# Sums of squares in four column groups, and an earlier start of the softmax bias, in a Macaron layer kernel

### What does this kernel compute?

```python
x = x + 0.5 * ffn(layernorm(x))
h = layernorm(x)
q, k, v = split_heads(lora_linear(h, W_qkv, b_qkv, A_qkv, B_qkv))   # 16 heads of 64
a = softmax(q @ k.T * 64 ** -0.5)
x = x + lora_linear(merge_heads(a @ v), W_proj, b_proj, A_proj, B_proj)
x = x + 0.5 * ffn(layernorm(x))
```

### What was edited?

Each sum of squares writes four groups of 16 PSUM partitions, at 0, 32, 64 and 96: output p goes to group p mod 4, and the two halves add up in each group. The maximum is taken by four reductions in place of one, over 16 partitions each, into 16 columns per K and per Q in place of four; `bmax` is moved to another place in SBUF. The logarithm and exponential of the bias come on ScalarE behind the copy of V's fifth output of the last block in place of its sixth. The first four score groups wait for 94, 95, 95 and 96 copies, in place of 96 before the first. The turn of the five PSUM banks is counted from the last output in place of from output 37, so that the last three outputs lie in banks 512, 1024 and 1536 in place of other three.

```diff
-BANK = {j: 512 * (j % 4) if j < FIRST else (0, 512, 1024, 1536, 3072)[(j - FIRST) % 5] for j in range(24 * NQB)}
+BANK = {j: 512 * (j % 4) if j < FIRST else (0, 512, 1024, 1536, 3072)[(j - 24 * NQB) % 5] for j in range(24 * NQB)}
...
-    bmax = rc.new("bmax", [16, 8], F32)
...
+    bmax = kb("bmax", [16, 8 * NQB], F32, 208.3125)
...
             for p in range(CH):
-                h = p // 4
-                pe.wait_ge(sem("sqd"), 2 * i + h + 1)
-                mm = pe.matmul(PS[0:16, bank:bank + QBL], selq[:, 16 * p:16 * (p + 1)],
-                               sqs[h][:, (p % 4) * QBL:(p % 4 + 1) * QBL], start=(p == 0), stop=(p == CH - 1))
+                h, g = p // 4, group(p)
+                if p % 4 == 0:
+                    pe.wait_ge(sem("sqd"), 2 * i + h + 1)
+                mm = pe.matmul(PS[g:g + 16, bank:bank + QBL], selq[:, 16 * p:16 * (p + 1)],
+                               sqs[h][:, (p % 4) * QBL:(p % 4 + 1) * QBL], start=(h == 0), stop=(h == 1),
+                               tile_position=(0, g))
...
-            if what == "mv" and b == 3 and p == 5:
+            if what == "mv" and b == 3 and p == 4:
                 act.wait_ge(sem("bound"), BD_PROD)
...
-        dve.reduce_max(bmax[0:16, 4 * w + b:4 * w + b + 1], PS[0:16, bank:bank + QBL], axis=AX.X
-                       ).then_inc(sem("bmx"), 1)
+        for i in range(4):
+            at = 4 * (NQB * w + b) + i
+            last = dve.reduce_max(bmax[0:16, at:at + 1], PS[32 * i:32 * i + 16, bank:bank + QBL], axis=AX.X)
+        last.then_inc(sem("bmx"), 1)
...
-            dve.reduce_max(sq32[0:16, 4 + w:5 + w], bmax[0:16, 4 * w:4 * w + 4], axis=AX.X)
+            dve.reduce_max(sq32[0:16, 4 + w:5 + w], bmax[0:16, 4 * NQB * w:4 * NQB * (w + 1)], axis=AX.X)
...
-        pe.wait_ge(sem("ev"), 24 * NQB)
         pe.wait_ge(sem("bound"), BD_BIAS)
         for g in range(NPP * NG + 3):
...
             pp, n = divmod(g, NG)
+            if g < 4:
+                pe.wait_ge(sem("ev"), 24 * NQB - (2, 1, 1, 0)[g])
```

### What does the profiler show before the change?

The page is one execution under the profiler, slowest core; times in us unless marked ns, Lnnn a source line. Parts: engine busy times, 40 slices in busy tenths (PEclk is TensorE's granted clock), DMA queues, the critical chain, the costliest instruction groups (busy, mean ns, idle before and its releaser), DMA issues.

```text
span 1344.7 us, 22491 instructions; the slowest of 8 cores (1326.9 to 1344.7 us)
## 1 busy us (share of the span) xinstructions
PE 1140.7 (85%) x7565; PEld 510.8 (38%) x7661; DVE 792.0 (59%) x1236; ACT 887.1 (66%) x1073; POOL 146.2 (11%) x209
## 2 busy tenths in 40 slices
PE   3877778697998999888889999999999789798984
PEld 1455556453443443222212222222222345566663
DVE  3644779845213201355665777776777754687874
ACT  2664566544334132999989999999999334565644
POOL 4220011202101000000010101010100200011001
PEclk9898999999999999899989999999999889899998
DMA  9953378959702000300101112211312643466753
GB/s 188 220 100 83 79 150 145 182 106 135 163 1 63 0 1 3 125 32 1 45 4 40 40 40 52 60 40 40 71 40 77 112 110 95 73 132 149 148 113 126
DMA packets 169823, 113.72 MB, mean 85 GB/s; under 512 B 135648, under 2 KB 149728, under 8 KB 169200
## 3 DMA queue, kind: packets, MB, share of 16 engines
q1 hardware_dynamic: 143568, 56.13, 20.6%
q0 software_dynamic: 26144, 56.15, 17.7%
HBM read 68.79 MB, written 25.17 MB: 70 GB/s over the span
## 4 chain that ended last, share of the span: by engine, by line
PE 40%; ACT 29%; issue 10%; DVE 7%; DMA 5%; DVEq 5%; SPq 2%; ACTq 0%; POOL 0%; POOLq 0%
ACT PT L1518 25%; PE PS L674 9%; PE PS L1217 8%; PE PS L626 7%; PE PS L1230 4%; DMA f1hT<-f1hb 2%; SPq L1108 2%; PE PS L685 2%; PE PS L1497 2%; DMA f1wcn<-cw 2%; PE PS L1391 2%; DMA f2hT<-f2hb 1%; PE PS L1449 1%; DVEq L896 1%; PE PS L1242 1%
## 5 line engine op out<-in xcount | busy, mean ns | idle before, releaser
L1518 ACT ACTIVATE PT<-PS,biasP 128x1024 bf16<-128x1024 f32 (+1 forms) x416 | 501.4, 1340 | 9.5 <-PE PS L1497 9.3
L1497 PE MATMUL PS<-Q,K 64*128 64x512 bf16 x1024 | 203.0, 385 | 44.4 <-ACT PT L1518 36.4
L1449 PE MATMUL PS<-PT,vals 128*64 128x512 bf16 x1024 | 155.7, 395 | 0.1
L1497 PEld LDWEIGHTS PS<-Q,K 64*128 64x128 bf16 x1024 | 46.8, 93 | 213.2 <-issue 213.1
L674 PE MATMUL PS<-f1hT,wcn 128*128 128x256 bf16 x768 | 99.7, 294 | 29.1 <-DMA f1hT<-f1hb 25.8
L1535 DVE RECIPROCAL sums<-sums 128x512 f32<-128x512 f32 x32 | 107.3, 3353 | 2.3
L674 PE MATMUL PS<-f2hT,wcn 128*128 128x256 bf16 x768 | 92.0, 280 | 8.1 <-DMA f2hT<-f2hb 7.6
L674 PEld LDWEIGHTS PS<-f1hT,wcn 128*128 128x128 bf16 x768 | 79.2, 105 | 46.1 <-issue 31.3
L1461 PE MATMUL PS<-PT,ones_c 128*32 128x512 bf16 x1024 | 88.8, 392 | 0.0
L674 PEld LDWEIGHTS PS<-f2hT,wcn 128*128 128x128 bf16 x768 | 75.6, 100 | 20.3 <-issue 8.8
L1526 DVE COPY sums<-PS 128x512 f32<-128x512 f32 x32 | 22.1, 691 | 102.6 <-PE PS L1461 102.5
(11 more groups left out here) (249 smaller groups left out, 1665.7 us busy)
## 6 DMA issues: line engine op xcount, KB each, us to landing
f1xl<-xs POOLq DMA_DIRECT2D x22, 512.0 KB, 9.1
x1d<-f1xl POOLq DMA_DIRECT2D x16, 512.0 KB, 6.0
xr<-x1d SPq DMA_DIRECT2D x16, 512.0 KB, 3.7
x2d<-xr SPq DMA_DIRECT2D x16, 512.0 KB, 3.3
f2xl<-x2d POOLq DMA_DIRECT2D x16, 512.0 KB, 4.6
y<-f2xl POOLq DMA_DIRECT2D x16, 512.0 KB, 3.6
wpf<-Wpj SPq DMA_DIRECT2D x4, 1024.0 KB, 8.2
f1wcn<-cw POOLq DMA_DIRECT2D x2, 1024.0 KB, 18.7
```

Source lines behind the costliest of these rows:

```text
L1449: mm = pe.matmul(PS[64 * h:64 * h + 64, o:o + QBL], vals[:, v:v + 64], raised(pp, i), start=(k == 0), stop=(k == KT - 1), tile_position=(0 ...
L1497: mm = pe.matmul(PS[0:128, o:o + QBL], KB[kt // 4][64 * h:64 * h + 64, ko:ko + 128], QB[qb][64 * h:64 * h + 64, p * QBL:(p + 1) * QBL], st ...
L1518: act.activation(PT[g % NPT][:, 0:w], PS[0:128, o:o + w], AF.Exp, bias=biasP[:, p:p + 1], scale=0.125).then_inc(sem("t_exp"), 1)
```

### How fast was the old version?

| | before |
|---|---|
| time, median of 3 runs | 1341.94 us (1341.78 to 1342.12) |
| profiled execution, its own time | 1346.22 us |
| its span on the slowest core (core 2) | 1344.7 us |
| spans of the cores | 1326.9 to 1344.7 us |
| TensorE busy / ScalarE busy / VectorE busy | 85% / 66% / 59% |
| TensorE busy from 440 to 520 us (projections) | 79.46 of 80 us |
| TensorE busy from 520 to 545 us (end of V, start of scores) | 20.74 of 25 us |
| ScalarE busy, exponentials of the attention (L1518) | 501.4 us |
| the eight reductions of the sums of squares (L1304) | 677 to 679 ns each |

### What was predicted before the run?

The prediction took TensorE to bound the stretch with the sums of squares; 10.2 (sums) + 1.6 (end of V) + 0.4 (banks) = 12.2 us off 1341.9 gave 1329.7 us, range 1327.0 to 1333.5 us.

### What happened to the run time?

Faster: a run takes 1.1% less time than it did.

The changed kernel takes 1328.05 us (median of 4, 1325.84 to 1330.27) against 1341.86 us of the kernel before, measured beside it: ratio 0.9892, 95% interval 0.9857 to 0.9927, a gain of 13.8 us by the medians. The forecast was 1329.7 us, with a range of 1327.0 to 1333.5.

The account below looks back on a forecast made before the run.

Parts of the forecast that it names:

- The price of a sum: Sums of squares on TensorE: eight products go from 1.82 us to 0.55 us, as in the attention's four column groups.
- the gain of the sums: Eight sums on TensorE give back 10.2 us, all on the path, as every engine that follows waits for the projections.
- 10.2 + 1.6: Savings before the first exponential: 10.2 us from the eight sums and 1.6 us at the end of V.
- the end of V: Last closing products to first exponential: bias ready early, three ScalarE copies of 0.55 us each before the scores; 1.6 us less.
- The reason given: TensorE bounds the stretch of the sums: from 440 to 520 us busy 79.46 of 80 us, products without a wait.
- the three added reductions: VectorE, idle most of this stretch: four reductions take about 2.7 us in place of 0.68; only the second sum comes close.
- A delay of all the squares: Strongest way to a slower kernel: all eight sums wait behind added reductions, 16.3 us, ending at 1346.0 us; slower 0.03.
- the turn of the banks: PSUM banks' other turn takes away one wait of 0.9 us at most, counted as 0.4 us.
- The forecast sum: Whole kernel: 10.2 + 1.6 + 0.4 = 12.2 us, handed on to the end by the attention and second FFN.

### Why was the prediction right, and where its terms were off?

Main cause: the eight sums of squares stood on TensorE's own path through the projections, and four column groups that work side by side cut each sum from 1.82 to 0.54 us, 8 x 1.28 = 10.2 us in all. The parts of the trace that hold the sums became 2.57 and 7.72 us shorter, 10.3 us, on every core. With the sums changed alone the kernel took 1331.77 us (ratio 0.9916, 0.9889 to 0.9943); with everything else changed and the sums left as they were it took 1339.77 us (0.9986, 0.9954 to 1.0018). With the same eight products in one, two and four groups a sum took 1.82, 0.96 and 0.54 us, so the overlap is what pays, not the narrow shape.

- The price of a sum was taken from the attention's column sums, products of nearly the same form in four groups, whose eight took 0.55 us: this was right, with 0.54 us measured. Reading the pitch (the start of the next row less its own) rather than the 0.38 us that each product is recorded with is what made this possible, since the recorded length is the same for a product that overlaps and for one that does not. The Trainium skill says in TensorEngine Tiling, section Key Properties, that different tiles of the array can load weights and multiply in parallel; this case's trace agrees: the eight weight loads of a sum take 0.11 us and its products 0.54 us, in place of 1.39 and 1.82 us with all in one group.
- That the gain of the sums reaches the first exponential was right: the stretch from the first sum to the first exponential fell from 123.7 to 111.9 us, by 11.8 us against the 10.2 + 1.6 that were forecast for it. That the two agree so closely is in part luck: the sums gave 10.3 us and the end of V 1.86 us, and a part between the second and the third sum, in which there is no sum, was 0.3 us longer by the medians.
- The reason given, that TensorE's products follow one another without a wait, was read from 440 to 520 us, and the first two sums stand ahead of that, at 415 and 422 us. Behind them TensorE stands still for 5.14 us until ScalarE has copied the low-rank parts, before and after the change. The gain of these two sums came through even so, because what ScalarE does in that time begins behind TensorE's own closing products: from those to the end of the stop it is 5.74 us in both kernels. Behind the stop TensorE runs at the lower clock for some us (granted 0.51 from 433.2 to 437.4 us in the kernel before), and how long differs from core to core: the 17 products up to the third sum took 5.4 to 6.5 us before and 5.6 to 6.6 us after.
- That the three added reductions cost nothing was right, but narrowly. They run 2.78 us for each sum on VectorE; where the second sum follows the first at the shortest distance, its squares are ready 0.25 us before TensorE asks for them. A delay of all the squares had been priced at 16.3 us; no sum waits for its squares on any of the eight cores.
- The end of V was put at 1.6 us and gave 1.86 us (3.78 to 1.92 us from the last closing products to the first exponential). The mechanism was the one that was forecast, with the bias ready early and ScalarE held by three copies; those three ran 1.57 us, not 1.65, and the first exponential came right behind them without a wait for the scores.
- The term that was mis-sized is the turn of the banks, put at 0.4 us as less than half of a wait of 0.9 us. The wait went away whole: the stretch from V's first product to the first of its second half fell from 24.3 to 25.9 us to 23.3 to 25.0 us over the cores, and with the old turn and the new sums it was 24.3 to 26.0 us again. The other wait of TensorE in this stretch, 1.9 us for ScalarE, stands in both kernels.

The forecast sum was 12.2 us; the stretches show 12.8 us and the times 13.8 us, with an interval of 9.8 to 19.2 us. Which part of the remaining 1 us is real, the runs do not tell. Nor do they part what the bias, the waits and the banks each do at the end of V.

### What carries over to other kernels?

Many narrow products in a row on a full TensorE, with few output columns, are worth spreading over column groups if each group can have its own PSUM partitions and the sum over groups is cheap elsewhere (here four reductions in place of one, on an engine with room): look in the trace for a product of that form that already runs so, and take its pitch as the price. A short serial chain over several engines at the end of a stage, here the bias, is best begun behind the last output that it needs and not behind the last output. Before work is added to an idle engine, look for the one place where its next deadline is nearest: here 5.5 us between two sums, of which 0.25 us are left. And a stretch that is full on average can hold a stop: here the 5.14 us behind the second sum are untouched, with ScalarE idle for 11.16 us just before it; whether the copies that TensorE waits for could be made in that time, no run shows.

### What did the runs show of the hardware?

The order of issue within a sum did not matter. When each product was followed by one of its own column group, four of the eight still started together and the other four 0.22 us later, and the sum took 0.56 us in place of 0.54; if products had to start in the order of issue, with 0.22 us between two of one group as with all eight in one group, the eight would have taken five such lengths, about 1.1 us. So products of other groups go ahead of one that waits for its own group. The records do not name the group of a product; that the four which start together are one of each group follows from the kernel with all eight in one group, whose products start 0.22 us apart.

On this the Trainium skill says two things in TensorE: Matmul & The Clock Gate, section The mechanism. It has weight loads pulled ahead of products in flight, which fits: the eight loads of a sum lay within 0.12 us, while four of its products started 0.22 us after the other four. And it has the products themselves start and end in the order of issue, by which, with pairs in one group, a sum would take 1.1 us (an estimate from the 0.22 us above). This case measured 0.56 us, and the measurement decides.
